# Norms without barriers, maxima between value tiles, all heads in one loop, a full-precision output projection and one more split key block

## The diff under test

The barriers after the load and after each norm go. The norm is applied in three token parts, each announced by a semaphore for which the projections of the first group wait. At the start, the gathers for the bias tables are issued after all three saves, the wait for the table stores moves behind the first NA projection's table store, and the table products move behind the third value bank and behind the last. In self attention the first unit's maxima stand after single value tiles, and the last value bank follows the first pair's scores. NA runs its four heads as one loop. The output projection multiplies once in fp32 with the unsplit output and weight, and in layer 0 the bias is added by VectorE in the residual addition. The second key block of self attention's fourth pair is split as well. Buffers are laid out anew to allow this. VectorE's and ScalarE's NA and value loops follow TensorE's in the same way and are left out here.

```diff
-SPLIT = [[True, p % 2 == 0] for p in range(PAIRS)]
+SPLIT = [[True, p % 2 == 0 or p == 3] for p in range(PAIRS)]
...
+                    [("yT", [P, 2, KC, CH], F32), ("res", [P, 2, CH], F32), ("xs1", [P, NT, C], F32)],
+                    [("xs0", [P, NT, C], F32), ("gt", [P, 8, RUNP], F32), ("gap", [P, 6016], F32),
+                     ("sk", [P, 4, T], F32R)])
...
+        XPARTS = 3
+        XW = T // XPARTS
+        def normal(b, layer, tokens):
+            return (2 * b + layer) * XPARTS + -(-tokens // XW)
         SAVES = (3 + KC * NCH // 2) * 16
...
             for b in range(B):
                 load(b)
-                phase_end(eng, next(ends))
                 norm(b, 0)
-                phase_end(eng, next(ends))
                 for g in range(G0):
                     proj("na", b, g)
                     na(b, g)
...
                 phase_end(eng, next(ends))
                 norm(b, 1)
-                phase_end(eng, next(ends))
                 for g in range(G1):
                     proj("causal", b, g)
                     causal(b, g)
...
         def v_bank(kind, n):
-            return VB[(n + (kind == "causal")) % 2]
+            return VB[(n + (kind != "na")) % 2]
...
+        def ahead_self(t):
+            last = NT - V_BANKS[-1][1] - 1
+            return AHEAD[len(AHEAD) * max(t - 1, 0) // last:len(AHEAD) * t // last]
...
-                hold(sp, s_tab, 5 * 16)
...
-                    if b == 0 and part == 1:
-                        gather_part()
                 if b == 0:
+                    gather_part()
                     gather_tables()
...
                         sp.wait_ge(s_tt, 2)
                         for h in range(8):
                             sp.dma_start(tt_d[h], tbl[:, h, :]).then_inc(s_tts, 16)
+                        hold(sp, s_tab, 5 * 16)
...
                 first = kind == "na" and b == 0 and g == 0
                 for n in range(NV if kind == "na" else 0):
-                    if first and n in (0, 2):
-                        tables(n // 2)
+                    if first and n == NV - 2:
+                        tables(0)
+                    if g == 0:
+                        pe.wait_ge(s_xn, normal(b, 0, (V_BANKS[n][0] + V_BANKS[n][1]) * P))
                     values(kind, gi, n)
                 if first:
+                    tables(1)
                     pe.wait_ge(s_tt, 2)
                 for c in range(NCH):
+                    if kind == "causal" and g == 0:
+                        pe.wait_ge(s_xn, normal(b, 1, (c + 1) * CH))
                     for m in (1, 0):
...
-                for hp in range(H0 // 2):
-                    m0 = n0 + hp * (2 * NT)
-                    total = 2 * NT
...
+                total = H0 * NT
...
+                for n in range(RING - 1):
+                    scores(n)
+                for n in range(total):
+                    if n + RING - 1 < total:
+                        scores(n + RING - 1)
...
+                    if n >= 1:
+                        pv(n - 1)
+                pv(total - 1)
...
+                    if u == 0 and t == V_BANKS[-1][0]:
+                        pe.wait_ge(s_pe, v * NV + NV)
...
                 v = group_index("self", b, g)
-                for n in range(NV):
-                    values("self", v, n)
-                    if n == 0:
-                        pe.wait_ge(s_lo, (v + 1) * (2 * NCH))
-                        pe.wait_ge(s_one, b * (3 * G0 + G1) + 3 * (g + 1))
-                    for it in beside_values(AHEAD, n):
-                        item(*it)
-                pe.wait_ge(s_pe, v * NV + NV)
+                for n in range(NV - 1):
+                    for i in range(V_BANKS[n][1]):
+                        value_tile("self", v, n, i)
+                        if n == 0 and i == 0:
+                            pe.wait_ge(s_lo, (v + 1) * (2 * NCH))
+                        for it in ahead_self(V_BANKS[n][0] + i):
+                            item(*it)
+                pe.wait_ge(s_one, b * (3 * G0 + G1) + 3 * (g + 1))
                 for n in range(UNITS * PAIRS):
                     u, p = n // PAIRS, n % PAIRS
+                    if n == 1:
+                        pe.wait_ge(s_pe, v * NV + NV - 1)
                     scores(u, p)
+                    if n == 0:
+                        values("self", v, NV - 1)
...
+                pe.wait_ge(s_wo, b * 32 + 16 * (layer + 1))
...
-                            pe.wait_ge(s_ol, n0 * 3 + (n - 1))
+                            pe.wait_ge(s_oy, n0 * 3 + (n - 1))
...
-                pe.wait_ge(s_ol, n0 * 3 + 3 * (c + 1))
+                pe.wait_ge(s_oy, n0 * 3 + 3 * (c + 1))
                 for m in range(KC):
                     n = c * KC + m
-                    if c == 0:
-                        pe.wait_ge(s_wl, (b * 2 + layer) * KC + (m + 1))
                     if n >= 4:
                         pe.wait_ge(s_oa, n0 * KC + (CREDIT + n - 3))
-                    bank = SC[:, (n % 4) * 512:(n % 4) * 512 + CH]
                     for k in range(KC):
-                        w = slice(m * P, (m + 1) * P)
-                        mm(bank, WoH[:, k, w], yH[:, c % 2, k, :], start=(k == 0), stop=False)
-                        mm(bank, WoH[:, k, w], yL[:, c % 2, k, :], start=False, stop=False)
-                        last = mm(bank, WoL[:, k, w], yH[:, c % 2, k, :], start=False, stop=(k == KC - 1))
+                        last = mm(SC[:, (n % 4) * 512:(n % 4) * 512 + CH], Wo[:, k, m * P:(m + 1) * P],
+                                  yT[:, c % 2, k, :], start=(k == 0), stop=(k == KC - 1))
                     last.then_inc(s_om, 1)
...
-                        dst = yH[:, c % 2, :, t * P:(t + 1) * P]
+                        dst = yT[:, c % 2, :, t * P:(t + 1) * P]
...
-                    if c == 0:
-                        act.wait_ge(s_wo, b * 32 + 16 * (layer + 1))
-                        for m in range(KC):
-                            w = slice(m * P, (m + 1) * P)
-                            nc.scalar.activation(WoH[:, :, w], Wo[:, :, w], ACT.Copy).then_inc(s_wh, 1)
-                    for m in range(KC if c and layer == 0 else 0):
-                        n = (c - 1) * KC + m
-                        act.wait_ge(s_or[n % 2], n0 * KC * 8 + 16 * (n // 2 + 1))
-                        nc.scalar.activation(res[:, n % 2, :], res[:, n % 2, :], ACT.Identity,
-                                             bias=bproj[:, m:m + 1]).then_inc(s_ob, 1)
...
-                for k in range(KC):
-                    nc.vector.tensor_scalar(XN[:, k, :], XN[:, k, :], gm[:, k:k + 1], rstd[:, k:k + 1],
-                                            ALU.subtract, ALU.mult)
+                for x in range(XPARTS):
+                    part = slice(x * XW, (x + 1) * XW)
+                    for k in range(KC):
+                        ins = nc.vector.tensor_scalar(XN[:, k, part], XN[:, k, part], gm[:, k:k + 1],
+                                                      rstd[:, k:k + 1], ALU.subtract, ALU.mult)
+                    ins.then_inc(s_xn, 1)
...
-                def lows(c):
...
-                        nc.vector.tensor_tensor(dst, src, add, ALU.add).then_inc(s_oa, 1)
+                        if layer == 0:
                             for x in range(TG):
-                lows(0)
-                for m in range(KC):
-                    w = slice(m * P, (m + 1) * P)
-                    dve.wait_ge(s_wh, (b * 2 + layer) * KC + (m + 1))
-                    nc.vector.tensor_tensor(WoL[:, :, w], Wo[:, :, w], WoH[:, :, w].bitcast(F32), ALU.subtract)\
-                        .then_inc(s_wl, 1)
-                for c in range(1, NCH + 1):
-                    if c < NCH:
-                        lows(c)
-                    tiles(c - 1)
+                                ins = nc.vector.scalar_tensor_tensor(
+                                    out=dst[:, :, x], in0=src[:, :, x], scalar=bproj[:, m:m + 1],
+                                    in1=add[:, :, x], op0=ALU.add, op1=ALU.add)
+                            ins.then_inc(s_oa, 1)
+                            if c % 2:
+                                dve.wait_ge(s_oa, n0 + (CREDIT + n + 1))
+                                for x in range(TG):
+                                    t = x * NG1 + c // 2
+                                    ins = nc.vector.bn_stats(st1[:, m, t, :], XN[:, m, t * P:(t + 1) * P])
+                                if c == NCH - 1:
+                                    ins.then_inc(s_bn, 1)
+                        else:
+                            nc.vector.tensor_tensor(dst, src, add, ALU.add).then_inc(s_oa, 1)
```

More of the change, by code:

```diff
@@ L311, in build @@
         PHI1, PLO1 = (x[:, :].rearrange("p (s n) -> p s n", s=3) for x in (QHc, QLc))
-        xs, sk, gt = [o["xs0"], o["xs1"]], o["sk"], o["gt"]
-        yH, yL, res, WoH, WoL = o["yH"], o["yL"], o["res"], o["WoH"], o["WoL"]
+        yT, res, sk, gt = o["yT"], o["res"], o["sk"], o["gt"]
```

(184 more changed lines are left out.)

3 lines of the change are left out of this document (removed).

## What the kernel has to compute

```python
x = x + _L0_conv_ref(_gn(x), W_qkv, b_qkv, rpb, W_proj, b_proj)   # cat(NA, self) @ W_proj + b_proj
x = x + _L1_conv_ref(_gn(x), Wq, Wk, Wv, Wo, rel_pos_bias, particle_rel_pos_bias)

def _gn(v, G=32, eps=1e-5):     # mean and variance over all tokens and 16 channels
    ...
    return ((g - m) / jnp.sqrt(s + eps)).reshape(v.shape)
```

## The kernel as it stood

| what | value |
|---|---|
| median of 3 runs | 4492.15 us (4487.08 to 4492.42) |
| time of the profiled execution | 4492.49 us |
| its span | 4490.7 us |
| TensorE (PE) busy | 4163.2 us, 93% |
| VectorE (DVE) busy | 2664.1 us, 59% |
| ScalarE (ACT) busy | 2732.8 us, 61% |
| GpSimd (POOL) busy | 2608.7 us, 58% |
| share of PE in the chain that ended last | 73% |

### One profiled run, no edit

One profiled execution on the slowest core, in us unless ns is written; L12 is line 12 of the kernel. 1 busy time (PEld: TensorE's weight loads), 2 busy tenths in 40 slices (PEclk: granted clock), 3 DMA queues, 4 the chain that ended last, 5 costly groups with the idle time before them and its releaser, 6 DMA issues.

```text
span 4490.7 us, 68371 instructions
## 1 busy us (share of the span) xinstructions
PE 4163.2 (93%) x23120; PEld 3270.4 (73%) x23120; DVE 2664.1 (59%) x6397; ACT 2732.8 (61%) x4639; POOL 2608.7 (58%) x2751
## 2 busy tenths in 40 slices
PE   5999999899987999999879999998999789999998
PEld 3887666666666878878859776666666668778787
DVE  3655777477755655546446557774777545546564
ACT  2755788477852646556337658885778436556472
POOL 1432888488831848557314428884888138567481
PEclk8999999999988999999989999999999899999999
DMA  6331000000024232332342400000000342332423
GB/s 197 78 85 28 24 18 11 16 18 18 10 60 138 69 109 72 106 101 74 109 145 62 105 16 18 19 9 17 18 18 9 97 111 74 108 94 82 118 65 97
DMA packets 188061, 294.26 MB, mean 66 GB/s; under 512 B 22660, under 2 KB 161890, under 8 KB 182314
## 3 DMA queue, kind: packets, MB, share of 16 engines
q1 hardware_dynamic: 185362, 285.17, 23.6%
q10 hardware_dynamic: 2352, 4.72, 0.3%
HBM read 146.89 MB, written 56.53 MB: 45 GB/s over the span
## 4 chain that ended last, share of the span: by engine, by line
PE 73%; DVE 8%; POOL 5%; ACT 5%; SPq 4%; DMA 3%; issue 2%; POOLq 0%; DVEq 0%; ACTq 0%
PE SC L882 36%; PE TP L882 18%; PE OV L882 13%; POOL QS L1874 4%; PE TP L997 3%; DVE YT L1635 2%; ACT Pb L1369 2%; DVE cmax L1641 2%; DMA QM<-QHc 2%; ACT PHI L1374 2%; SPq L683 1%; SPq L674 1%; DVE cmax L1686 1%; PE TP L1216 1%; DMA res<-res_d 1%
## 5 line engine op out<-in xcount | busy, mean ns | idle before, releaser
L1874 POOL TENSOR_TENSOR QS<-Pb,PHI 128x384 fp32r<-128x384 f32 x1344 | 1318.9, 1011 | 416.3 <-ACT PHI L1374 415.0
L1887 POOL TENSOR_TENSOR QLc<-Pb,QHc 128x384 fp32r<-128x384 f32 x1008 | 998.9, 1016 | 566.3 <-ACT QHc L1412 553.9
L1369 ACT ACTIVATE Pb<-SC 128x768 f32<-128x768 f32 x864 | 701.6, 812 | 314.0 <-PE SC L882 302.5
L1410 ACT ACTIVATE Pb<-SC 128x768 f32<-128x768 f32 (+1 forms) x528 | 414.1, 784 | 337.0 <-PE SC L882 335.8
L1374 ACT ACTIVATE PHI<-SC 128x768 fp32r<-128x768 f32 (+1 forms) x864 | 573.8, 664 | 0.0
L1641 DVE TENSOR_REDUCE cmax<-SC 128x1 f32<-128x512 f32 x732 | 459.0, 627 | 116.3 <-PE SC L882 115.8
L882 PE MATMUL SC<-XN,Wg 128*128 128x384 f32 x1536 | 502.7, 489 | 18.0 <-SPq L477 16.9
L1641 DVE TENSOR_REDUCE cmax<-TP 128x1 f32<-128x512 f32 x708 | 448.9, 634 | 110.5 <-PE TP L882 110.2
L882 PE MATMUL SC<-QS,KST 128*128 128x384 f32 x1728 | 506.6, 374 | 1.7 <-issue 1.7
L882 PE MATMUL SC<-KST,QS 96*128 96x512 f32 (+3 forms) x1020 | 433.2, 429 | 42.7 <-DVE cmax L1641 26.9
L882 PEld LDWEIGHTS SC<-XN,Wg 128*128 128x128 f32 x1536 | 292.2, 191 | 220.8 <-issue 22.8
(11 more groups left out here) (173 smaller groups left out, 8638.2 us busy)
## 6 DMA issues: line engine op xcount, KB each, us to landing
QM<-q_d SPq DMA_DIRECT2D x80, 288.0 KB, 3.8
QB<-q_d SPq DMA_DIRECT2D x72, 288.0 KB, 3.7
res<-res_d SPq DMA_DIRECT2D x96, 192.0 KB, 2.4
KB<-KA SPq DMA_DIRECT2D x96, 192.0 KB, 5.6
KST<-KH SPq DMA_DIRECT2D x48, 288.0 KB, 4.4
QB<-anx_d SPq DMA_DIRECT2D x96, 144.0 KB, 5.3
QA<-q_d SPq DMA_DIRECT2D x144, 96.0 KB, 2.6
Wg<-in_wgrp SPq DMA_DIRECT2D x17, 768.0 KB, 4.2
```

Of the source, the lines that this page charges most:

```text
L1369: nc.scalar.activation(dst.rearrange("p (k n) -> p k n", k=2), ST[:, n % 2, :, 0:CH], ACT.Exp).then_inc(f_ex, 1)
L1410: nc.scalar.activation(Pb[:, o:o + w * CH].rearrange("p (k n) -> p k n", k=w), ST[:, n % 2, 0:w, 0:CH], ACT.Exp).then_inc(c_ex, 1)
L1874: nc.gpsimd.tensor_tensor(PLO[:, n % 3, k * CH:(k + 1) * CH], Pb[:, o:o + CH], PHI[:, n % 3, k * CH:(k + 1) * CH].bitcast(F32), ALU.subtract)\
L1887: nc.gpsimd.tensor_tensor(PLO1[:, n % 3, k * CH:(k + 1) * CH], Pb[:, o:o + CH], PHI1[:, n % 3, k * CH:(k + 1) * CH].bitcast(F32), ALU.subt ...
```

## Expected

TensorE was taken to set the pace in nearly all touched stages, so changes to its queue were summed: 20 + 9 + 15 + 12 + 19, 75 us less, output projection about zero, giving 4417 us; range 4388 to 4445.

## Measured

Run time went down by 2.3%.

The changed kernel takes 4386.43 us (median of 4 runs, 4385.35 to 4389.62) against 4492.11 us before: 105.7 us less, ratio 0.9768 with a 95% interval of 0.9752 to 0.9785. The profiled execution took 4389.62 us, its span is 4387.8 us.

The account below looks back on a forecast made before the run.

Parts of the forecast that it names:

- The step that failed: Self attention's value stage: spreading the maxima gives about 4 us in each of four groups, 15 us.
- Fourth pair split: Self attention: two products at 0.17 replace one at 0.67, 0.3 us per unit; 0.2 taken for GpSimd bursts, 19 us.
- The feared slower end: Self attention: three double pairs in a row make GpSimd late, 0.98 us per unit, +94, 4530 us; chance slower 0.04.
- Start and norms: Barriers at start and norms: 20 us without the store wait behind the first norm, 9 us at the other norms.
- the other three norms: Norms after the first: they end at a save or DMA issue, which stays; together 9 us gained.
- NA in one loop: Neighbourhood attention: eight head-pair starts idle 15.6 us on issue, then the pipe refills; half the starts go, 12 us.
- Output projection: Output projections: full products cost +48 us over 24 chunks; weight split and layer 0 waits give 50 back, about zero.

## Looking back

### Why the prediction was too small

The direction was right and the size was off: 75 us were forecast, 105.7 came, and the time fell 1.6 us below the range of 4388 to 4445 us. The main cause of the gain, and of the miss, is the value stage in front of self attention's first unit: the stretch from the last query projection to the first value product, in which 18 value tiles are projected and the first unit's row maxima are computed. With the old order of that stage put back alone, the kernel took 4430.4 us, 43.9 us more than the changed kernel; the prediction had 15 us for it.

**The step that failed** is how that stage was measured. The prediction read it between two rows of the chain, from 867.75 to 894.4 us, 26.6 us, set 16 us for 18 tiles and some 4 us for maxima against it, and took about 4 us of what was left as the gain in each of four groups. The stage is longer at both ends. It runs from 864.2 to 903.7 us, 39.5 us. The row at 867.75 is already the second of the five banks (four of four tiles, one of two), so the stretch that was read holds 14 of the 18 tiles; and the first value product comes 9.3 us behind its end. In the changed kernel the four stages take 25.5 or 25.6 us each, so the gain was 9.4 to 14.0 us per group and not 4. Two things make up the difference.

First, the waits. In the old order the first unit's maxima come four or five pieces in a row behind a bank's value tiles, and VectorE first has to finish the bank's own copy. The chain of the kernel before, inside this stage, shows it:

```profile
871.37 0.61 ACT VX L1328
871.98 0.02 issue
872.00 0.69 DVE VX L1569
872.69 1.21 DVE cmax L1641 x2
873.90 0.04 issue
873.94 0.50 PE TP L882
```

From 871.4 to 873.9 us the end hangs on ScalarE and VectorE, not on TensorE; the same comes back behind the third and the fourth bank. Behind the last bank no tile is left to hide it, and this part lay behind the row at which the prediction stopped reading:

```profile
894.40 0.40 ACT VX L1328
...
894.82 0.42 DVE VX L1569
...
895.59 1.63 DVE cmax L1641 x3
...
897.25 0.17 DVE MM L1646
```

In the changed kernel one or two maxima stand behind each single tile, so VectorE reduces them while TensorE makes the next tile, and the chain stays on TensorE:

```profile
842.19 2.01 PE TP L883 x17
844.20 0.12 PE SC L883
844.32 1.17 PE TP L883 x9
845.49 1.13 PE SC L883 x9
846.62 0.11 PE TP L1038
846.73 2.02 PE SC L883 x17
```

With this spread order kept and the last bank alone moved back ahead of the first scores, the kernel took 4389.0 us, 2.5 us more and within the scatter: the spread is the cause, not the moved bank.

Second, the clock. In the same stage of the kernel before, the second bank and the fourth, of 32 matmul instructions each, ran at different granted clocks (the figure behind the brackets of the last engine):

```profile
867.75:871.34 3.59, 3.59 (x34) 3.59 (x33) 0.69 (x1) 0.61 (x1) 0.00 (x0) 1.00 0.81 164
881.95:888.12 6.17, 6.17 (x34) 6.17 (x33) 0.69 (x1) 0.00 (x0) 0.00 (x0) 0.57 0.00 0
```

Between the two TensorE had waited for VectorE in three pieces, of 1.55, 1.39 and 0.39 us. The row of 6.17 us stands in the chain of the kernel before, in the stage that the prediction read, and was not priced. Put to the test: with the old order, and products that nobody reads put into the waits, the granted clock was 0.96 to 1.00 and the four stages took 137.4 us in the trace instead of 147.8. In the time of the whole kernel this filled order was 5.7 us faster (4424.6 us), and there the ranges overlap. The Trainium skill, in "TensorE: Matmul & The Clock Gate", section "What's actually happening", says that a hardware monitor sets TensorE's clock by how busy it has recently been, at 1.2 or 2.4 GHz; the stages' 0.76 to 0.91 with waits, and 0.96 to 1.00 with the waits filled, agree with it.

How much of the 45.6 us between the old order's four stages (147.8 us) and the changed kernel's (102.2) is which? Idle time of TensorE is 22.6 of them (31.8 against 9.2). The other 23.0 are busy time for the same number of instructions (116.0 against 93.0). Most of that is the clock's: as an estimate, the share of the clock that was not granted, times the stage's length, gives 3.2, 9.9, 3.2 and 4.4 us for the four stages, together 20.6. Inside that one run two stages took 35.0 us and one 41.2, at nearly the same idle time (7.9 to 8.0 us) and granted clocks of 0.91 and 0.76. So the waits themselves and the clock that fell with them are about equal parts. This split is read from one trace of each kernel. The filled order's 10.4 us are less than the clock's share, since its added products cost TensorE time of their own.

**The other terms.**

- Fourth pair split: 19 us forecast, 20.6 measured by undoing it alone. The size was right, the reason only in part. The prediction took 0.3 us per unit (384 queries of one head, 96 in all) from TensorE and gave 0.1 back for a GpSimd that gets late in bursts. In the traces the unit's period falls by the whole 0.3 us, from 15.64 to 15.35, and is 15.64 again with the split undone. GpSimd goes from 88% to 95.5% busy, and TensorE's waits for its low parts grow from 8.5 to 12.0 us in the whole kernel, 0.04 us per unit. The feared slower end, a subtraction of 0.98 us of lateness in each unit, did not occur. Why the kernel's time moved by 20.6 us and not by 28 stays open, so the closeness of 19 is in part luck.
- Start and norms: 29 us forecast, 20 at the start and 9 at the other three norms. At the start 12.7 us came (first NA transposition at 114.3 instead of 127.0 us). Putting all six barriers back alone costs 16.8 us, of which some 13 lie in the stretches beside them. In that run the first transposition comes at 120.2 us, so 6.8 us of the start are not the barriers'; by elimination they came with the new order of gathers and table products, which was not run alone. In front of the second image 3.6 us came: from the last causal value product to the first NA transposition it is 174.2 us before and 170.6 after. The norm in front of the causal layer gave nothing: from the norm's first statistics product to the first causal maximum it is 54.4 us before and 54.3 after in the first image, although the projection starts earlier. The chain of after shows why:

```profile
1304.40 2.73 DMA res_d<-XN
...
1309.32 9.09 SPq L655
1318.45 6.31 SPq L766
...
1345.78 5.65 SPq L674
1351.47 0.61 SPq L674
1352.19 10.09 DMA QM<-QHc
```

  From the save to the first maximum the end hangs on SyncE issuing transfers (SPq) and then on one transfer of 10 us; TensorE's earlier projection only waits longer for it. The prediction had said that an issue chain stays there, and still booked a gain.
- NA in one loop: 12 us forecast, about 8 seen (from the first transposition to the last value product, four groups of 104.1 to 104.9 us became 102.4 to 102.6). The reason given was wrong: the prediction put the 15.6 us of issue time before first scores on eight starts of a head pair, but it is 15.5 after, though half of these starts are gone, so it belongs to the four group starts. What shrank is TensorE's wait for ScalarE's exponential when the pipe fills, from 16.8 us in 12 waits to 11.6 us in 8. This was read from the traces and not run alone.
- Output projection: zero forecast; with the split form put back alone the kernel took 4392.6 us, 6.2 us more, with overlapping ranges. It stays open whether it is worth anything.

The parts, most of them measured by putting one back alone, add up to 43.9 + 20.6 + 16.8 + 6.8 + 8, 96 us; with the unclear 6 of the projection, 102 of the 105.7. The runs of one kernel lie 4 to 15 us apart, so this closeness shows no more than that no large part is missing. Start and norms stand in the sum with 23.6 us, while the stretches named above show 16 of them.

### What to carry to other kernels

Measure a stage from the last thing before it to the first useful thing after it, not between two rows of the same engine: what another engine still has to finish behind the last row is part of the price. Where a fast producer feeds a slower consumer, put the consumer's pieces singly between the producer's other work; here that turned stages of 37 us into 25.5 without removing any work. Where a row takes nearly twice its usual time at an unchanged shape, look at the granted clock there and put the loss into the sum: here such a row, 6.17 instead of 3.59 us, ran at a granted clock of 0.57.

### What was not expected of the hardware

More work for TensorE made a stage shorter: 65 added matmul instructions in one value stage went with 34.7 us instead of 41.2, and with a granted clock of 0.96 instead of 0.76. GpSimd was 95.5% busy in 100 us of self attention, and the unit that it feeds still became 0.3 us shorter, all that the prediction had taken off TensorE. That the pairs with a single subtraction let it catch up is a guess that no run tests.
